# Weight loads of a feed-forward moved from SyncE's queue to ScalarE's, with a new order of steps

## The edit

The function that issues a chunk load and the two branches that call it move from SyncE's program to ScalarE's, with the same waits. All three lists of steps are replaced. No step is added or removed in kind; the lists differ in the order of steps and in which steps of which items stand in the first and last list. An excerpt of the list `FIRST_STEPS` after the change is shown under the diff of the code.

```diff
@@ -505,14 +489,6 @@
 
     @block.sync
     def _(sp):
-        def chunk(dst, c, loaded):
-            r = c % W_CHUNKS
-            if c < W_CHUNKS:
-                sp.dma_start(dst.rearrange("p (t d) -> p t d", d=D),
-                             ins["L0_ffn_w1"][r * D:(r + 1) * D, :].rearrange("(t p) d -> p t d", p=P)).then_inc(loaded, 16)
-            else:
-                sp.dma_start(dst, ins["L0_ffn_w2"][r * P:(r + 1) * P, :]).then_inc(loaded, 16)
-
         def weight(n):
             sp.dma_start(natural[n], ins["L0_xcond_w" + n].rearrange("(c p) d -> p c d", p=P)).then_inc(sm["w_in_" + n], 16)
 
@@ -580,20 +556,6 @@
                 sp.wait_ge(sm["cond_out"], 16)
                 i = take(sp, "cond", kind, l, b)
                 sp.dma_start(cond[i][0:K, :], cond_dram[b].partition_broadcast(K)).then_inc(sm[f"cond_in{i}"], 16)
-            elif kind == "s_load":
-                if l < 2:
-                    sp.wait_ge(sm["cond_out"], 16)
-                    after_head(sp, "h_br", ("1", C))
-                    after_head(sp, "h_M", C - 1)
-                elif l >= 2:
-                    after_head(sp, "w_sum", l - 2)
-                chunk(w_raw[l % 2], l, sm[f"w_in{l % 2}"])
-            elif kind == "w_load":
-                if l < 2:
-                    after_head(sp, "w_sum", ALL_CHUNKS - 2 + l)
-                else:
-                    after_head(sp, "w_round", l - 2)
-                chunk(w_raw[l % 2], l, sm[f"w_in{l % 2}"])
             elif kind == "fb1_load":
                 after_head(sp, "w_round", ALL_CHUNKS - 1)
                 sp.dma_start(fb1[:, :], ins["L0_ffn_b1"].partition_broadcast(P)).then_inc(sm["fb1_in"], 16)
@@ -1161,9 +1123,31 @@
         act.dma_start(cond2, ins["cond_1024"]).then_inc(sm["cond2_in"], 16)
         act.dma_start(b2_row, ins["L0_xcond_b2"].partition_broadcast(B)).then_inc(sm["b2_in"], 16)
 
+        def chunk(dst, c, loaded):
+            r = c % W_CHUNKS
+            if c < W_CHUNKS:
+                act.dma_start(dst.rearrange("p (t d) -> p t d", d=D),
+                              ins["L0_ffn_w1"][r * D:(r + 1) * D, :].rearrange("(t p) d -> p t d", p=P)).then_inc(loaded, 16)
+            else:
+                act.dma_start(dst, ins["L0_ffn_w2"][r * P:(r + 1) * P, :]).then_inc(loaded, 16)
+
         for kind, l, b in ORDER:
             lane, own = b % LANES, b % STATES
-            if kind == "h_R":
+            if kind == "s_load":
+                if l < 2:
+                    act.wait_ge(sm["cond_out"], 16)
+                    after_head(act, "h_br", ("1", C))
+                    after_head(act, "h_M", C - 1)
+                else:
+                    after_head(act, "w_sum", l - 2)
+                chunk(w_raw[l % 2], l, sm[f"w_in{l % 2}"])
+            elif kind == "w_load":
+                if l < 2:
+                    after_head(act, "w_sum", ALL_CHUNKS - 2 + l)
+                else:
+                    after_head(act, "w_round", l - 2)
+                chunk(w_raw[l % 2], l, sm[f"w_in{l % 2}"])
+            elif kind == "h_R":
                 act.wait_ge(sm["last_in_" + l], 16)
                 act.wait_ge(sm["g511_in"], 16 * len(GAINS))
                 act.activation(last_row[l], last_row[l], ACT.Copy, scale=col(G511 + NORMED[l])).then_inc(sm["h_R"], 1)
```

More of the change, by code:

```diff
@@ L71 @@
[L71 to L80, removed]
@@ new lines @@
+    ("W1b", 0, 1), ("W1", 2, 3), ("gelu", 0, 1), ("n_r", 0, 0), ("x_hi", 1, 0), ("h_hi2", 0, 1), ("tm_lo", 2, 3),
+    ("cond", 0, 1), ("lnp", 1, 2), ("r_p", 1, 2), ("f_m", 2, 4), ("beta", 1, 2), ("sq1", 2, 2), ("sq2", 2, 2),
+    ("g_lo", 0, 1), ("f_g", 3, 4), ("f_m", 3, 4), ("r_q", 2, 2), ("hat_q", 2, 2), ("W1b", 2, 3), ("f_sa", 0, 4),
+    ("W2", 0, 1), ("W2b", 0, 1), ("T_q", 2, 2), ("gelu", 2, 3), ("f_sb", 0, 4), ("h_hi2", 2, 3), ("t1", 0, 1),
+    ("tq_hi", 2, 2), ("t2", 0, 1), ("W2", 2, 3), ("f_sc", 0, 4), ("f_rn", 0, 4), ("f_rn", 1, 4), ("x_lo", 1, 0),
@@ new lines @@
+    ("t3", 0, 1), ("g_lo", 2, 3), ("q", 2, 2), ("tq_lo", 2, 2), ("r_p", 0, 1), ("f_rn", 2, 4), ("f_q2", 0, 4),
+    ("f_T2", 0, 4), ("lnp", 0, 1), ("qb", 2, 2), ("f_T2o", 0, 4), ("f_q2", 1, 4), ("beta", 0, 1), ("sq1", 1, 1),
+    ("x_lo", 0, 0), ("q_hi", 2, 2), ("W2b", 2, 3), ("f_T2", 1, 4), ("L", 2, 2), ("sq2", 1, 1), ("q_lo", 2, 2),
+    ("r_q", 1, 1), ("f_rn", 3, 4), ("f_q2", 2, 4), ("hat_q", 1, 1), ("f_T2o", 1, 4), ("f_T2", 2, 4), ("T_q", 1, 1),
+    ("t1", 2, 3), ("f_T2o", 2, 4), ("f_q2", 3, 4), ("Lb", 2, 2), ("f_T2", 3, 4), ("tq_hi", 1, 1), ("q", 1, 1),
@@ new lines @@
+    ("x_hat", 2, 0), ("n_hat", 0, 0), ("x_hi", 2, 0), ("tq_lo", 1, 1), ("n_beta", 0, 0), ("x_hat", 3, 0),
+    ("f_T2o", 3, 4), ("smax1", 2, 2), ("x_lo", 2, 0), ("smax2", 2, 2), ("t2", 2, 3), ("sq1", 0, 0), ("t3", 2, 3),
+    ("x_hi", 3, 0), ("qb", 1, 1), ("q_hi", 1, 1), ("x_lo", 3, 0), ("f2", 0, 4), ("exp", 2, 2), ("sq2", 0, 0),
+    ("x_hat", 4, 0), ("L", 1, 1), ("lnp", 2, 3), ("x_hat", 5, 0), ("r_q", 0, 0), ("x_hi", 4, 0), ("x_hi", 5, 0),
+    ("hat_q", 0, 0), ("x_T", 0, 0), ("T_q", 0, 0), ("q_lo", 1, 1), ("f_out", 0, 4), ("r_p", 2, 3), ("rc1", 2, 2),
@@ new lines @@
+    ("rc2", 2, 2), ("x_T", 1, 0), ("x_lo", 4, 0), ("tq_hi", 0, 0), ("Lb", 1, 1), ("tq_lo", 0, 0), ("pm", 2, 2),
+    ("x_T", 2, 0), ("q", 0, 0), ("x_T", 3, 0), ("f_load", 0, 3), ("x_lo", 5, 0), ("phi", 2, 2), ("qb", 0, 0),
+    ("beta", 2, 3), ("plo", 2, 2), ("q_hi", 0, 0), ("U", 2, 2), ("smax1", 1, 1), ("Ub", 2, 2), ("smax2", 1, 1),
+    ("f_x1", 0, 3), ("x_T", 4, 0), ("x_T", 5, 0), ("exp", 1, 1), ("f_s1", 0, 3), ("q_lo", 0, 0), ("un1", 2, 2),
+    ("rc1", 1, 1), ("un2", 2, 2), ("rc2", 1, 1), ("pm", 1, 1), ("L", 0, 0), ("u_hi", 2, 2), ("Lb", 0, 0),
@@ new lines @@
+    ("h_br", ("q", 4), -1), ("n_ag", 0, 1), ("h_add", "q", -1), ("h_br", ("k", 1), -1), ("n_load", 0, 2),
+    ("h_sig", 0, -1), ("h_br", ("k", 2), -1), ("n_bn", 0, 2), ("h_br", ("k", 3), -1), ("h_R", "k", -1),
+    ("h_load", 0, -1), ("h_sc", ("k", 0), -1), ("n_ag", 0, 2), ("n_load", 0, 0), ("n_r", 0, 1), ("n_hat", 0, 2),
+    ("h_T", ("q", 0), -1), ("h_sc", ("k", 1), -1), ("h_br", ("k", 4), -1), ("h_Te", ("q", 0), -1), ("n_hat", 0, 1),
+    ("h_T", ("q", 1), -1), ("h_T", ("q", 2), -1), ("h_T", ("q", 3), -1), ("n_beta", 0, 1), ("h_sc", ("k", 2), -1),
@@ new lines @@
+    ("sq1", 0, 1), ("n_bn", 0, 0), ("sq2", 0, 1), ("h_sc", ("k", 3), -1), ("r_q", 0, 1), ("h_Te", ("q", 1), -1),
+    ("n_ag", 0, 0), ("h_br", ("v", 0), -1), ("h_Te", ("q", 2), -1), ("h_br", ("v", 1), -1), ("h_load", 1, -1),
+    ("x_load", 0, 0), ("h_load", 2, -1), ("h_Te", ("q", 3), -1), ("n_hat", 0, 0), ("n_r", 0, 2),
+    ("h_br", ("v", 2), -1), ("h_R", "v", -1), ("cond2_set", 0, -1), ("n_r", 0, 0), ("h_add", "k", -1),
+    ("h_sc", ("v", 0), -1), ("h_T", ("k", 0), -1), ("h_load", 3, -1), ("h_Te", ("k", 0), -1), ("h_T", ("k", 1), -1),
@@ new lines @@
+    ("h_T", ("k", 2), -1), ("n_beta", 0, 0), ("n_beta", 0, 2), ("n_bn", 0, 3), ("h_Te", ("k", 1), -1),
+    ("h_br", ("v", 3), -1), ("sq1", 0, 0), ("sq1", 0, 2), ("sq2", 0, 2), ("h_T", ("k", 3), -1), ("hat_q", 0, 1),
+    ("h_sc", ("v", 1), -1), ("h_Te", ("k", 2), -1), ("sq2", 0, 0), ("h_sc", ("v", 2), -1), ("h_br", ("v", 4), -1),
+    ("h_Te", ("k", 3), -1), ("r_q", 0, 0), ("h_A", 0, -1), ("h_amax", ("A", 0), -1), ("x_bn", 0, 0), ("x_bn", 1, 0),
+    ("h_amax", ("w2", 0), -1), ("h_load", 4, -1), ("T_q", 0, 1), ("n_ag", 0, 3), ("x_bn", 2, 0), ("h_A", 1, -1),
@@ new lines @@
+    ("h_amax", ("w2", 1), -1), ("h_R", "1", -1), ("tq_hi", 0, 1), ("n_r", 0, 3), ("x_bn", 3, 0), ("r_q", 0, 2),
+    ("h_A", 2, -1), ("h_A", 3, -1), ("hat_q", 0, 0), ("x_bn", 4, 0), ("n_hat", 0, 3), ("x_bn", 5, 0), ("x_ag", 0, 0),
+    ("x_ag", 1, 0), ("h_amax", ("A", 1), -1), ("x_r", 0, 0), ("tq_lo", 0, 1), ("T_q", 0, 0), ("h_amax", ("A", 2), -1),
+    ("x_hat", 0, 0), ("h_br", ("1", 0), -1), ("h_amax", ("w2", 2), -1), ("x_hi", 0, 0), ("tq_hi", 0, 0),
+    ("x_hat", 1, 0), ("h_sc", ("v", 3), -1), ("h_amax", ("A", 3), -1), ("tq_lo", 0, 0), ("h_mx1", "A", -1),
@@ new lines @@
+    ("h_br", ("1", 1), -1), ("h_mxT", "A", -1), ("h_add", "v", -1), ("h_mx2", "A", -1), ("x_lo", 0, 0),
+    ("h_mxB", "A", -1), ("h_br", ("1", 2), -1), ("h_const", "A", -1), ("x_hi", 1, 0), ("h_sc", ("1", 0), -1),
+    ("h_T", ("v", 0), -1), ("h_br", ("1", 3), -1), ("hat_q", 0, 2), ("h_hi", ("A", 0), -1), ("h_Te", ("v", 0), -1),
+    ("h_hi", ("A", 1), -1), ("h_sc", ("1", 1), -1), ("x_lo", 1, 0), ("x_hat", 2, 0), ("T_q", 0, 2), ("tq_hi", 0, 2),
+    ("h_lo", ("A", 0), -1), ("tq_lo", 0, 2), ("h_T", ("v", 1), -1), ("h_sc", ("1", 2), -1), ("h_lo", ("A", 1), -1),
@@ new lines @@
+    ("h_hi", ("A", 2), -1), ("h_T", ("v", 2), -1), ("x_T", 1, 0), ("h_Te", ("v", 1), -1), ("h_T", ("v", 3), -1),
+    ("h_br", ("1", 4), -1), ("pad", 0, 1), ("h_lo", ("A", 2), -1), ("h_Te", ("v", 2), -1), ("h_sc", ("1", 3), -1),
+    ("h_Te", ("v", 3), -1), ("h_hi", ("A", 3), -1), ("h_add", "1", -1), ("x_hat", 3, 0), ("x_hi", 2, 0),
```

(82 more changed lines are left out.)

236 lines of the change are left out of this document (48 added, 188 removed), and 38 rows, old and new, of tables (FIRST_STEPS, LAST_STEPS, SLOT_LAG).

## The program it belongs to

```python
def xcond(x_cls, ctx, noise):                # cond_1024, ctx_1024, layernorm(x)
    x_in = ln(ctx); k = x_in @ wk + bk; v = x_in @ wv + bv
    slots = q_mu + exp(q_logsig) * noise     # (16, 100, 512)
    for _ in range(3):
        prev = slots
        q = ln(slots) @ wq + bq
        attn = softmax(einsum('bnd,bkd->bnk', k, q) * 512 ** 0.5) + 1e-8
        attn = attn / attn.sum(axis=1, keepdims=True)
        slots = einsum('bnk,bnd->bkd', attn, v) @ wu + bu + prev
        slots = gelu(ln(slots) @ w1 + b1) @ w2 + b2 + slots
        slots = ln(slots + x_cls[:, None, :])
    return slots

def weight_quant(w):                         # w1 is (2048, 512), w2 (512, 2048)
    scale = 1 / clip(mean(abs(w)), 1e-5)
    return clip(round(w * scale), -1, 1), scale

def qlinear(x, w, b):                        # act_quant: x * 127 / max|x| of the row, rounded
    xq, sx = act_quant(x); wq, sw = weight_quant(w)
    return einsum('bsd,hd->bsh', xq, wq) / (sx * sw) + b

x = x + xcond(cond_1024, ctx_1024, layernorm(x))
out = x + qlinear(gelu(qlinear(ln(layernorm(x)), w1, b1)), w2, b2)
```

## Baseline

| | before |
|---|---|
| median of 3 runs | 1216.79 us (1215.11 to 1220.82) |
| profiled execution | 1207.65 us, span 1205.9 us |
| TensorE (PE) busy | 1073.2 us, 89% |
| VectorE (DVE) busy | 1020.7 us, 85% |
| ScalarE (ACT) busy | 575.0 us, 48% |
| GpSimd (POOL) busy | 471.2 us, 39% |
| main hardware DMA queue | 94.49 MB, 31.6% of 16 engines' span |
| chain that ended last | DVE 43%, PE 24%, DMA 13%, issue 9%, POOL 5%, ACT 5% |

### Its profile

The page is one execution under the profiler, slowest core; times in us unless marked ns, Lnnn a source line. Parts: engine busy times, 40 slices in busy tenths (PEclk is TensorE's granted clock), DMA queues, the critical chain, the costliest instruction groups (busy, mean ns, idle before and its releaser), DMA issues.

```text
span 1205.9 us, 35121 instructions
## 1 busy us (share of the span) xinstructions
PE 1073.2 (89%) x14761; PEld 847.2 (70%) x14761; DVE 1020.7 (85%) x2059; ACT 575.0 (48%) x1314; POOL 471.2 (39%) x473
## 2 busy tenths in 40 slices
...
GB/s 278 116 171 223 203 163 102 59 139 9 135 8 136 8 131 13 102 43 72 73 49 89 36 108 11 133 8 134 10 104 40 64 80 38 43 24 20 15 14 7
DMA packets 130694, 96.82 MB, mean 80 GB/s; under 512 B 99581, under 2 KB 99605, under 8 KB 129386
## 3 DMA queue, kind: packets, MB, share of 16 engines
q1 hardware_dynamic: 129984, 94.49, 31.6%
...
## 4 chain that ended last, share of the span: by engine, by line
DVE 43%; PE 24%; DMA 13%; issue 9%; POOL 5%; ACT 5%; SPq 1%; DVEq 0%; ACTq 0%; POOLq 0%
DMA xbig<-in_ctx 11%; PE psum L630 4%; DVE st L863 4%; PE psum L768 4%; DVE xtmp L985 3%; DVE st L968 3%; DVE state L872 3%; POOL st L1271 3%; PE psum L622 3%; DVE hbuf L1128 2%; DVE hat L869 2%; DVE state L1068 2%; DVE S L1020 2%; PE psum L781 2%; DVE st L1132 2%
## 5 line engine op out<-in xcount | busy, mean ns | idle before, releaser
L1271 POOL TENSOR_TENSOR st<-st,const 100x1 f32<-100x1 f32 x176 | 124.2, 711 | 278.7 <-DVE st L866 278.5
L630 PE MATMUL psum<-w_M,S 128*100 128x512 f16 x576 | 139.8, 390 | 12.9 <-ACT S L1230 12.8
L1274 POOL TENSOR_TENSOR xbig<-xtmp,xbig 128x512 f16<-128x512 f32 x96 | 113.5, 1190 | 96.2 <-ACT xbig L1241 96.1
L630 PE MATMUL psum<-w_w,S 128*100 128x512 f16 x576 | 135.6, 381 | 2.4 <-ACT S L1237 2.4
L1221 ACT ACTIVATE e<-psum,st,const 128x100 f32<-128x100 f32 x288 | 120.9, 435 | 32.7 <-DVE st L1032 32.5
L622 PE MATMUL psum<-S,w_A 128*128 128x100 f16 x2304 | 114.2, 208 | 12.6 <-ACT S L1212 12.6
L622 PEld LDWEIGHTS psum<-S,w_A 128*128 128x128 f16 x2304 | 108.1, 97 | 18.4 <-issue 15.4
L744 PE MATMUL psum<-S,xbig 128*128 128x100 f16 x2304 | 110.6, 207 | 8.5 <-DMA xbig<-xbig 7.2
L768 PE MATMUL psum<-phi,xbig 128*128 128x100 f16 (+1 forms) x2304 | 116.4, 212 | 0.0
L744 PEld LDWEIGHTS psum<-S,xbig 128*128 128x128 f16 x2304 | 105.9, 97 | 13.3 <-issue 9.3
L630 PEld LDWEIGHTS psum<-w_M,S 128*100 128x100 f16 x576 | 70.1, 128 | 62.2 <-issue 19.5
...
## 6 DMA issues: line engine op xcount, KB each, us to landing
...
hbuf<-in_L_ffn_w SPq DMA_DIRECT2D x8, 1024.0 KB, 5.3
row_fb<-in_L_ffn_w SPq DMA_DIRECT2D x8, 1024.0 KB, 5.9
...
```

The lines of the kernel that those rows point to most:

```text
L630: mm = pe.matmul(bank[0:K, :], s[:, c, :], W[w][:, a, c, :], start=(first and c == 0 and a == 0), stop=(not first and c == C - 1))
L1271: pool.tensor_tensor(dst[0:n, :], var, col(MHALF, n), ALU.pow).then_inc(sm[kind], 1)
L1274: return pool.tensor_tensor(dst, src, hi, ALU.subtract)
```

## Measured

Change in run time: +0.97%.

The changed kernel takes 1227.43 us (median of 4, 1226.04 to 1228.67) against 1217.39 us of the kernel before (median of 4, 1215.11 to 1220.82). The ratio is 1.0097, with a 95% interval of 1.0069 to 1.0124: slower by about 10 us, just above the predicted range. The profiled execution after took 1228.67 us, span 1226.9 us. Single executions scatter by more than the loss, and a difference between these two traces overstates it.

The account below looks back on a forecast made before the run. The prediction took TensorE to bound the steady part, busy 283.73 of 300 us, with VectorE close behind. It summed 1216.8 - 9 (head) with nothing for the steady order to 1207.8, about 1208 us, range 1190 to 1227 us.

Parts of the forecast that it names:

- The head: From 60 to 240 us, where sixteen weight chunks are read: a quarter to a third of 30 idle us, some 9 us, gained.
- TensorE's 30 idle us: From 60 to 240 us TensorE was busy 149.9 of 180 us; a quarter to a third of the rest counted as gained.
- SyncE's wait for GpSimd: SyncE stood 58.9 us for GpSimd before transposes; the prediction said this remains.
- the two waits: SyncE's waits before second-pass chunk loads, 24.0 us for a ScalarE rounding and 19.8 us for a VectorE sum, taken off SyncE.
- The order behind the first list: Steady part: order new, no step removed, idle time 16.3 us per 300; no gain and no loss counted.
- The strongest way to the other side: Waits move into ScalarE's stream and the steady order loses 0.4 us in some 13 items: 1231 us; slower by over 0.5%: 0.28.
- waits in ScalarE's stream: At the head, moved waits hold up exponentials and evictions TensorE needs, about a fifth of 43.8 us.

## Review

### Why the prediction was wrong

**The main cause.** The change is slower because of the new order of steps after the first list, and not because ScalarE issues the weight loads. With the new first list and ScalarE's loads but the old order after it, the kernel took 1219.94 us; with the old first list and SyncE's loads but the new order after it, 1227.29 us; the whole change took 1227.43 us, the kernel before 1217.39 us. The new order costs 7.5 us behind the new first list (1227.43 - 1219.94) and, by its ratio of 1.0089, about 11 us behind the old one. The new first list with its loads costs 3.6 us by its medians with the old order behind it (1219.94 against 1216.30 in the same comparison, ratio 1.0034), and nothing with the new one. In the traces the last four items take 178.1 and 179.5 us in the two kernels with the old order there and 184.7 and 186.8 us in the two with the new one, so by these single traces 5 to 9 us of the loss lie at the end.

**The head was to give 9 us: it gave nothing.** The prediction took a quarter to a third of TensorE's 30 idle us from 60 to 240 us as gained, since SyncE would no longer stand in front of chunk loads with transposes behind them. Those waits did go. But TensorE was busy 149.92 us of that stretch, where it had been busy 149.90, and the first item ended 1.4 us later. SyncE's wait for GpSimd ahead of transposes rose from 58.9 to 103.5 us: the issuing engine came earlier to the next wait, for data that came no earlier. GpSimd began to write what the transposes of the third, fourth and fifth item read at 132.28, 234.16 and 289.44 us, before at 128.65, 233.12 and 287.92. Fifteen of the sixteen loads were issued later than before, the last at 205.7 us where it had been 196.5. The prediction had seen SyncE's wait for GpSimd and kept it at its old size. That is the step that failed first. It also put one of the two waits in the wrong pass: the 19.8 us for VectorE's sum lie between 60 and 135 us, ahead of loads of the first pass, as the second pass began at 138.36 us. The 9 us do not change by that, as they were taken as a share of the idle time.

**The order behind the first list was to be neutral: it cost the loss.** The prediction reasoned that no step is removed from the repeated order, counted no gain and no loss there, and had no term for the new order of the last items. Measured, the order behind the first list costs the 7.5 to 11 us above. In the traces the eleven items from the first to the twelfth result took 727.1 us after and 714.7 us before, and the last four 186.8 and 179.5 us. Of the 12.4 us among the eleven only a part is the order's: with the new first list and the old order behind it, they took 720.9 us, which leaves 6.2 us, or 0.6 us an item. TensorE was busy for 94.6% and VectorE for 90% of the repeated part, so there was little slack, and "no step removed" said nothing on how the waits would fall. This is the step that made the sign wrong.

**The strongest way to the other side was half right.** It named a loss in the new order, 0.4 us an item, and waits in ScalarE's stream worth 9 us. The first came, at about 0.6 us an item by the two traces with the new first list, and the last four items, which it did not name, added 8.7 us there (186.8 against 178.1). Of the second no more than the 3.6 us above, the whole cost of the first list with its loads, shows in the runs.

**What did not bring the time back.** The changed trace shows VectorE busy 36 us longer, most of it in one instruction, `plo`, the remainder that a 16-bit copy of the attention weights leaves; it stands while GpSimd reads SBUF (mean 758 ns before, 1283 ns after). It looks like the cause. Moving two VectorE steps brought the mean to 815 ns and VectorE's busy time down by 23 us, and the kernel took 1227.73 us, no less. Making GpSimd wait shortened the longest of these instructions from 2.66 to 1.44 us, and the kernel took 1229.57 us. Each of the two also brought a new wait (12.8 us of VectorE, 14.0 us of GpSimd), so they show that these repairs gain nothing, and not that the stalls are free.

**What stays open.** Which steps of the new order carry the loss is not settled, nor is how it divides between the repeated part and the last items, as no run exchanged one of them alone. TensorE's mean granted clock in the last four items was 0.91 and 0.92 with the old order and 0.90 and 0.89 with the new one, and whether that adds to the loss was not tested. What moving the loads is worth without the new first list was not run either. TensorE waits longer for normed slots (4.2 to 12.1 us) and quantized rows (0.6 to 11.7 us) under the new order, shorter for two other inputs. But the two crossed kernels (new first list with the old order behind it, and the reverse), 7.4 us apart, wait equally long for these four together (34.2 and 34.4 us). Putting half of VectorE's steps back into the old order removed the wait for the first quantized tile and raised that for `plo` to 22.5 us, at 1233.09 us. The five mixtures of the two orders by engine were 7 to 44 us slower than the old order behind the same first list. In four of them a wait stands far above what either order has by itself: 21.3 us of VectorE for GpSimd in three (6.4 us under the old order), 13.8 us of TensorE for a PSUM buffer in one (2.1 us under the new order).
